# State-space recurrence, GRU and experts on one core: limbs loaded in six transfers, loop bodies of eighteen periods, and a norm whose root is taken by logarithm and exponential

## The chip, the cores and the metric

The kernel is one program on one core of one Trainium2 chip. The metric is the device time of one execution in microseconds, the median of several runs. The engines are TensorE (PE; its weight loads are PEld), VectorE (DVE), ScalarE (ACT), GpSimd (POOL) and SyncE (SP, which here only issues DMA transfers).

## What is computed

The input `x` is 64 sequences of 750 steps of 64 features, in float32. Three parts follow one another:

```python
def _ssm_layer(x, A_log, Dp, W_dbc, W_dt, b_dt):
    A = -jnp.exp(A_log)
    dbc = jnp.einsum('ble,ce->blc', x, W_dbc)
    delta, Bm, Cm = jnp.split(dbc, [DT_RANK, DT_RANK + N_STATE], axis=-1)
    delta = jax.nn.softplus(jnp.einsum('blr,er->ble', delta, W_dt) + b_dt)
    dA = jnp.exp(delta[..., None] * A)
    dBx = (delta * x)[..., None] * Bm[:, :, None, :]
    # h[t] = dA[t] * h[t-1] + dBx[t], by a scan
    y = jnp.einsum('blen,bln->ble', hs, Cm)
    return y + Dp * x
# three layers; between layers two neighbouring steps are averaged: 750, 375, 187 steps
h = ssm(x)
h = h + gru(layernorm(h))      # dense + gelu, then a GRU over 187 steps
h = h + experts(layernorm(h))  # 8 experts, top 2
def _layernorm(x, axis=-1, eps=1e-05):
    m = jnp.mean(x, axis=axis, keepdims=True)
    v = jnp.var(x, axis=axis, keepdims=True)
    return (x - m) / jnp.sqrt(v + eps)
```

## The kernel before

The recurrence (`ssm`) works in chunks of five steps (T = 5): 150, 75 and 38 chunks for the three layers, 263 in all. One *period* handles one chunk and is software-pipelined: in period p TensorE makes the products of chunk p and the broadcasts of delta for chunk p + 1, the projections of chunk p + 2 are prepared, and the output of chunk p − 1 is reduced. Each engine has its own instruction stream; all order between them is by semaphores written by hand.

In one period GpSimd runs ten multiplies (L341, half a step each): the state times dA. VectorE adds dBx to each (L398) and in every second one first multiplies B in (L394). The product delta x comes to TensorE as three bfloat16 *limbs*, whose sum is the float32 value: `products` (L529) multiplies `ub` (limbs as weights) by `ua` (limbs as moving data) over 72 rows of the partition axis, L541, and in every second half step `sel` by `rdx`, L544. `delta_broadcast` (L602) multiplies `al` by `row`, and ScalarE takes its exponential (L511) into the state's buffer.

SP issues all transfers of a period in one order. `store_y` (L269) has five issues; `load_x` has one in layer 0, and `load_y` in layers 1 and 2 has six (L216, L217). `limbs_in` loads the limbs of chunk p + 1 from DRAM: two issues for `ub` (L254), eight for `ua` (L259), one for `rdx` (L261). From layer 1 on `store_x` adds one. `limbs_out` stores the limbs of chunk p + 2 when VectorE has made them (`s_p2`), in four issues (L236 to L238), waits for `ud` to land, loads `row` in three (L243), and stores `uad` (L245). TensorE starts the products of a chunk when all `ub` and `ua` transfers are in: `s_um` at `PRODUCTS` for each use of that buffer, 16 a transfer.

`plan` (L121) says which periods are a loop and which are straight code. A loop body is six periods: periods 2 to 145 in 24 passes (layer 0), 152 to 217 in 11 (layer 1), 227 to 256 in 5 (layer 2). All others are straight code. Each engine runs `Fori` over its own copy of the body, with wait values computed from the pass number; `thirds` and `halves` count uses of buffers that come back every third and every second chunk.

ScalarE's function tables are loaded where an activation needs another table than the one that is loaded; the one ahead of the recurrence is named by hand:

```python
act.preload_act_table_set("natural_log_exp_and_others")
```

The tail has, in this order, the first norm (`norm("t")`), a dense layer with gelu, the GRU (sigmoid and tanh), the second norm (`norm("t2")`), routing and experts. A norm has twelve groups of 512 columns. Per group: TensorE averages by a product with `ones` (L1063), VectorE centers (L854; in the first norm it also adds the skip, L848), ScalarE squares (L979), TensorE averages the squares (L1068), ScalarE takes the root (`root`, L986), VectorE inverts it (L860) and multiplies (L862) in `scale`. ScalarE does the root of group i and then the square of group i + 1.

Of the kernel before, what the change touches and what calls it, by code (L numbers as in the profile page):

```python
# [7 lines left out]
ACT = mybir.ActivationFunctionType  # L8


HALF = 64
PAIRS = 32
T = 5
# [9 lines left out]
GROUPS = [(q, (0, 3, 6, 9, 12, 14)[m], (3, 3, 3, 3, 2, 2)[m]) for m in range(6) for q in range(4)]  # L23
STEPS = len(GROUPS)
LIMB9 = range(9)
ROW_PARTS, ROW_STEPS = ((0, 3), (3, 9), (9, 16)), (0, 4, 12)
YG = 4

# [12 lines left out]
def ssm(nc, io):  # L41

    ctx = ExitStack()
    with ctx:
# [6 lines left out]
        def sem(name):  # L51
# [15 lines left out]
        ua = [sb(f"ua{k}", [128, 4, T * 4, HALF], BF16) for k in range(2)]  # L67
        ub = [sb(f"ub{k}", [128, 2, HALF, T * 4], BF16) for k in range(2)]
# [32 lines left out]
        uad = nc.dram_tensor("uad", [2, 2, 3, 4, T * 4, HALF], BF16, kind="Internal").ap()  # L101
# [4 lines left out]
        S = {n: sem(n) for n in (  # L106
            "s_const s_w0 s_w1 s_ea s_at s_as s_az s_ai s_al s_wb s_xq s_ud s_ux s_rdx0 s_rdx1 s_bt s_m s_dt s_q0 s_q1 s_q2 s_ua s_xt0 s_xt1 s_xt2 s_yl s_xp s_tr s_xo s_xs s_xin s_x1s s_zb s_za s_rz s_zl s_dl s_dd s_p0 "
            "s_r1 s_p1 s_p2 s_us s_row00 s_row01 s_row02 s_row10 s_row11 s_row12 s_um0 s_um1 s_cp s_cz s_db s_exp s_dxb s_u s_h s_c s_ev s_y").split()}
# [4 lines left out]
        block = ctx.enter_context(nc.Block())  # L113
        NCONST = 8 * 16
        ZEROED = 7
        PRODUCTS = 10 * 16
        Z, B_, C_ = 0, 1, 2

        turn = [0]

        def plan():  # L121

            out = [("one", p) for p in (-3, -2, -1, 0, 1)]
            for l in range(3):
                a, b = FIRST[l] + 2, FIRST[l] + CHUNKS[l] - 4
                if l == 2:
                    b -= 1
                n = (b - a + 1) // 6
                out.append(("loop", a, n))
                nxt = FIRST[l + 1] + 2 if l < 2 else TOTAL + 2  # L130
                out += [("one", p) for p in range(a + 6 * n, nxt)]
            return out

        def run(eng, period):

            def layers(p):
                return [layer_of(g) if 0 <= g < TOTAL else None for g in range(p - 1, p + 4)]
            for item in plan():
                if item[0] == "one":
                    p = item[1]  # L140
                    turn[0] = 0
                    period(p, p % 3, layers(p), p)
                else:
                    _, a, n = item
                    with eng.Fori(0, n) as i:
                        turn[0] = i
                        for j in range(6):
                            period(i * 6 + (a + j), (a + j) % 3, layers(a + j), a + j)

        def wait(eng, s, value, least):  # L150

# [6 lines left out]

        def thirds(c, c0):

            return turn[0] * 2 + (c0 // 3 + 1)

        def halves(c, c0):

            return turn[0] * 3 + (c0 // 2 + 1)

        def half_step(v, t, f):

# [3 lines left out]
        def _(sp):  # L172
# [74 lines left out]
            def limbs_in(c, c0):  # L247

                k, free, there = c0 % 2, snap(sp, c * SLOTS - SLOTS), snap(sp, c * 16 + 16)
                wait(sp, S["s_dxb"], free, (c0 - 1) * SLOTS)  # L250
                sp.wait_ge(S["s_us"], there)
                for b in range(2):
                    src = ubd[k].rearrange("l x (b n) g -> b (l x) (n g)", b=2)[b].unsqueeze(0).broadcast_to([3, 12, HALF * T * 4])
                    sp.dma_start(ub[k][b:72:2, b, :, :], src).then_inc(s_um[k], 16)  # L254
                sp.wait_ge(S["s_ua"], there)
                for x in range(4):
                    for b in range(2):
                        src = uad[k, b, :, x].rearrange("l g e -> l (g e)").unsqueeze(1).broadcast_to([3, 3, HALF * T * 4])
                        sp.dma_start(ua[k][2 * x + b:72:8, x, :, :], src).then_inc(s_um[k], 16)  # L259
                sp.wait_ge(S["s_ux"], there)  # L260
                sp.dma_start(rdx[k][0:24, :, :], ux[k].rearrange("l (r e) x -> (l r) (e x)", e=16)).then_inc(s_rdx[k], 16)  # L261

# [372 lines left out]
def tail(nc, io):  # L635

    ctx = ExitStack()
    with ctx:
# [191 lines left out]
        def _(dve):  # L830
# [25 lines left out]

            def scale(pre):
                def body(i, k, i0):
                    dve.wait_ge(S[pre + "_sd"], i + 1)
                    nc.vector.reciprocal(sd[k][:], sd[k][:]).then_inc(S[pre + "_rs"], 1)  # L860
                    dve.wait_ge(S[pre + "_rs"], i + 1)
                    nc.vector.tensor_tensor(xT[:, cols(i)], xT[:, cols(i)], sd[k][:], ALU.mult).then_inc(S[pre + "_xn"], 1)  # L862
                return body
# [106 lines left out]
        @block.scalar  # L970
        def _(act):
            act.wait_ge(S["t_c"], NC_)
            act.wait_ge(S["t_z"], 7)

            def square(pre):
                def body(i, k, i0):
                    act.wait_ge(S[pre + "_xc"], i + 1)
                    wait(act, pre + "_var", i - 1, i0 - 1)
                    nc.scalar.activation(sq[k][:], xT[:, cols(i)], ACT.Square).then_inc(S[pre + "_sq"], 1)  # L979
                return body  # L980

            def root(pre):
                def body(i, k, i0):
                    act.wait_ge(S[pre + "_var"], i + 1)
                    wait(act, pre + "_xn", i - 1, i0 - 1)
                    nc.scalar.activation(sd[k][:], bank[4 + k][:], ACT.Sqrt, bias=eps[:, 0:1]).then_inc(S[pre + "_sd"], 1)  # L986
                return body

            def norm(pre):
                square(pre)(0, 0, 0)  # L990

                def both(i, k, i0):
                    root(pre)(i, k, i0)
                    square(pre)(i + 1, 1 - k, i0 + 1)
                run2(act, NG - 1, both)
                root(pre)(NG - 1, (NG - 1) % 2, NG - 1)

            act.wait_ge(S["t_c"], NC_)
            norm("t")
            act.wait_ge(S["t_w"], 4)  # L1000

            def gelu(i, k, i0):
                for b in range(2):
                    act.wait_ge(S["t_h1"], i * 2 + (b + 1))
                    at = bass.ds(i * (GS * SEQS), GS * SEQS)
                    nc.scalar.activation(hg[:, at].rearrange("p (s b n) -> p s b n", s=GS, b=2)[:, :, b, :],
                                         bank[2 * k + b][:, 0:GN].rearrange("p (s n) -> p s n", s=GS), ACT.Gelu, bias=b1[:, 0:1]).then_inc(S["t_gel"], 1)
            run2(act, GC, gelu)

            def gru(i, k, i0):  # L1010
                for s in range(GS):
                    m = i * GS + s
                    g_ps = bank[2 + (s + k) % 2]
                    act.wait_ge(S["t_pg"], m + 1)
                    nc.scalar.activation(rt[HALF:128], g_ps[HALF:128, 0:SEQS], ACT.Sigmoid, bias=brz[HALF:128, 0:1]).then_inc(S["t_rz"], 1)
                    wait(act, "t_n2", m, i0 * GS + s)
                    nc.scalar.activation(zt[:], g_ps[0:HALF, 0:SEQS], ACT.Sigmoid, bias=brz[0:HALF, 0:1]).then_inc(S["t_gz"], 1)
                    act.wait_ge(S["t_rn"], m + 1)
                    nc.scalar.activation(nt[:], un[HALF:128], ACT.Tanh).then_inc(S["t_nt"], 1)  # L1019
                    if i0 > 0 and s in (2, 4):  # L1020
                        state_out(i - 1, 1 - k, i0 - 1, s // 4)

            def state_out(i, k, i0, b):

                act.wait_ge(S["t_hs"], (i + 1) * GS)
                wait(act, "t_h4", i, i0)
                nc.scalar.activation(hx[HALF * b:HALF * b + HALF], hs[k][:, :, PAIRS * b:PAIRS * b + PAIRS], ACT.Copy).then_inc(S["t_hc"], 1)  # L1027

            run2(act, GC, gru)
            for b in range(2):  # L1030
                state_out(GC - 1, 0, GC - 1, b)

            norm("t2")
            act.wait_ge(S["t_lg"], 1)
            nc.scalar.activation(pr[:], pr[:], ACT.Exp).then_inc(S["t_ex"], 1)

            def experts(i, k, i0):
                for b in range(2):
                    for m in range(4):
                        n = i * 8 + (b * 4 + m)  # L1040
                        act.wait_ge(S["t_e1"], n + 1)
                        if m == 0:
                            wait(act, "t_ps", (i * 2 + (b - 1)) * TILES, (i0 * 2 + b - 1) * TILES)
                        nc.scalar.activation(he[b][:, m, :], bank[m % 2][:], ACT.Gelu, bias=eb1[:, m:m + 1]).then_inc(S["t_eg"], 1)
            run2(act, NG, experts)
# [197 lines left out]
```

## Time and profile before

| what | value |
| --- | --- |
| median of 3 runs | 7409.08 us (7395.01 to 7424.6) |
| profiled execution, its own time | 7387.87 us |
| its span, first to last instruction | 7386.1 us |
| mean granted TensorE clock | 0.893 of full |
| busy: PE, DVE, ACT, POOL | 79%, 80%, 65%, 84% of the span |
| recurrence | to about 6460 us of the span |
| first norm, GRU, second norm, routing and experts | about 6500, 6590, 7057 and 7117 us on |

Engines' busy times are sums over the span. Releasers are inferred from semaphore events; "issue" is time in which an engine waited for nothing that the profile shows. SPq is the queue that SP issues to. L numbers are lines of the kernel.

### The profile page before, as it was taken

To read this page: it belongs to the slowest core of one execution; us is meant where nothing else is said; L and a number is where in the kernel's file an instruction comes from. 1 tells how busy PE (TensorE), PEld (TensorE's weight loads), DVE (VectorE), ACT (ScalarE), POOL (GpSimd) and SP (SyncE) were. 2 spreads that over 40 slices of the span, in tenths; PEclk is the share of its full clock that TensorE was granted. 3 is DMA by queue.
4 is the path that set the end of the run, shared out by engine and by line. 5 is a ranking of instruction groups with operands and counts; after the bars stand their busy time and mean duration, and the time that the engine had idled before them with its cause. 6 is when DMAs were issued, how large, how long until landed. Compare 5 with 4: busy or idle time off the path is not lost. (4 is left out here: it accounts for less than half of the span.)

```text
span 7386.1 us, 167923 instructions
## 1 busy us (share of the span) xinstructions
PE 5818.7 (79%) x49385; PEld 3493.5 (47%) x49385; DVE 5901.6 (80%) x7664; ACT 4773.4 (65%) x11190; POOL 6179.8 (84%) x2677
## 2 busy tenths in 40 slices
PE   5887777877778777777777787777778778768879
PEld 3444444444444444444444444444444444436645
DVE  5888888888888888888888888888888888755578
ACT  5767766776777677677666676676667667533322
POOL 6999999999999999999999999999999999900000
PEclk9999999999999999999999998999999988965569
DMA  3222222222222222222333333333333333210000
GB/s 92 55 55 54 55 56 54 55 55 56 54 54 55 56 56 54 55 56 56 73 66 66 66 66 66 66 66 66 67 79 67 67 65 66 50 38 0 0 3 15
DMA packets 1411686, 406.21 MB, mean 55 GB/s; under 512 B 1220833, under 2 KB 1346804, under 8 KB 1410053
## 3 DMA queue, kind: packets, MB, share of 16 engines
q1 hardware_dynamic: 1410821, 395.12, 23.6%
q8 instruction: 488, 8.00, 0.5%
q14 instruction: 377, 3.09, 0.1%
HBM read 273.38 MB, written 121.48 MB: 53 GB/s over the span
## 5 line engine op out<-in xcount | busy, mean ns | idle before, releaser
L341 POOL TENSOR_TENSOR h<-h 128x1024 f32<-128x1024 f32 x2624 | 6126.1, 2379 | 249.9 <-DVE h L398 211.7
L511 ACT ACTIVATE h<-psD 128x480 f32<-128x480 f32 (+1 forms) x6312 | 3483.5, 592 | 1513.9 <-PE psD L602 1433.5
L398 DVE TENSOR_TENSOR h<-h,psX 128x1024 f32<-128x1024 f32 x2630 | 3200.0, 1220 | 1033.5 <-POOL h L341 689.8
L602 PE MATMUL psD<-row,al 128*128 128x160 bf16 x16832 | 2011.2, 243 | 758.2 <-ACT h L511 609.8
L602 PEld LDWEIGHTS psD<-row,al 128*128 128x128 bf16 x16832 | 1324.4, 101 | 1406.7 <-ACT h L511 1108.2
L614 PE MATMUL psC<-h,cz 128*32 128x320 f32 x16832 | 1659.6, 468 | 6.8 <-DVE h L398 4.0
L394 DVE TENSOR_TENSOR psX<-psX,bt 128x1024 f32<-128x1024 f32 x1315 | 1610.1, 1224 | 17.5 <-PE psX L544 16.7
L544 PE MATMUL psX<-rdx,sel 128*128 128x256 bf16 x5260 | 866.4, 288 | 541.8 <-DVE h L398 393.3
L544 PEld LDWEIGHTS psX<-rdx,sel 128*128 128x128 bf16 x5260 | 416.5, 99 | 1222.6 <-issue 759.3
L541 PE MATMUL psX<-ua,ub 128*128 128x256 bf16 x5260 | 874.7, 290 | 43.7 <-DVE h L398 30.6
L541 PEld LDWEIGHTS psX<-ua,ub 128*128 128x128 bf16 x5260 | 597.9, 151 | 495.7 <-issue 240.5
L519 ACT ACTIVATE ysb<-psC 128x320 f32<-128x320 f32 x1052 | 461.5, 439 | 61.3 <-PE psC L614 26.7
L819 POOL TENSOR_TENSOR hT<-hx,hT 128x352 f32 (+1 forms) x17 | 15.8, 929 | 575.8 <-ACT hx L1027 575.8
L614 PEld LDWEIGHTS psC<-h,cz 128*32 128x32 f32 x16832 | 339.6, 110 | 307.7 <-issue 46.2
L826 POOL TENSOR_TENSOR hcp<-hT,xnT 128x512 f32 (+1 forms) x12 | 15.3, 1274 | 274.1 <-PE bank L1155 260.7
L453 ACT ACTIVATE xin<-xin 128x160 f32<-128x160 f32 x113 | 38.0, 336 | 302.4 <-DVE xin L413 249.3
L887 DVE SCALAR_TENSOR_TENSOR un<-bank,bn,rt 64x64 f32<-64x64 f32 x187 | 54.4, 291 | 177.7 <-PE bank L1118 152.8
L571 PE MATMUL psS<-xin,wbd 128*128 128x160 f32 x526 | 165.8, 407 | 27.6 <-DMA xin<-xT_in 24.4
L479 ACT ACTIVATE zt<-psS,bd,wdt 128x160 f32<-128x160 f32 x263 | 127.5, 485 | 86.4 <-PE psS L572 84.7
L560 PE MATMUL psS<-xin,wbd 128*128 128x160 f32 x526 | 180.1, 438 | 3.8 <-DVE xin L413 2.6
L471 ACT ACTIVATE cz<-psS 64x160 f32<-64x160 f32 x526 | 172.2, 327 | 15.0 <-PE psS L560 3.5
L1117 PE MATMUL bank<-zn,whh 128*128 128x64 f32 x374 | 123.0, 432 | 70.9 <-DVE zn L895 70.9
(132 smaller groups left out, 4329.5 us busy)
## 6 DMA issues: line engine op xcount, KB each, us to landing
ub<-ubd SPq DMA_DIRECT2D x526, 90.0 KB
ua<-uad SPq DMA_DIRECT2D x2104, 22.5 KB
row<-ud SPq DMA_DIRECT2D x263, 157.5 KB
row<-ud SPq DMA_DIRECT2D x263, 135.0 KB
ud<-d SPq DMA_DIRECT2D x526, 60.0 KB, 1.9
y<-ysb SPq DMA_DIRECT2D x1315, 16.0 KB, 2.5
yld<-y SPq DMA_DIRECT2D x450, 40.0 KB
row<-ud SPq DMA_DIRECT2D x263, 67.5 KB
```

Source lines behind the costliest of these rows:

```text
L341: nc.gpsimd.tensor_tensor(now, now, before, ALU.mult).then_inc(S["s_u"], 1)
L394: nc.vector.tensor_tensor(spread, spread, b_t, ALU.mult).then_inc(S["s_m"], 1)
L398: nc.vector.tensor_tensor(now, now, new, ALU.add).then_inc(S["s_h"], 1)
L471: nc.scalar.activation(cz[kc][h, :, 0:3:2, 8 * b:8 * b + T].rearrange("p (x a) h t -> p x a h t", a=2), psS[h, zone].rearrange("p (x t a h ...
L511: nc.scalar.activation(hb[ke][:, :, :, :, e0:e0 + ne].rearrange("p a t x e -> p (a t x) e"), psD[i % 2][:, 0:ne * COLS].rearrange("p (e c) ...
L519: nc.scalar.activation(ysb[:, g, :], psC[:, 0:T * HALF], ACT.Copy).then_inc(S["s_ev"], 1)
L541: last = nc.tensor.matmul(out, ub[k][:, :, :, g].rearrange("p b n -> p (b n)"), ua[k][:, :, g, :], start=True, stop=True)
L544: last = nc.tensor.matmul(psX[:, s % 2, j // 2, 256 * (j % 2):256 * (j % 2) + 256], sel[:, j, :], one, start=True, stop=True)
L560: nc.tensor.matmul(psS[:, zone], wbd[:, C_ + ls[1] % 2, :], xin[k][:], start=True, stop=True).then_inc(S["s_cp"], 1)
L571: nc.tensor.matmul(psS[:, zone], wbd[:, Z, :], xin[kx][:], start=True, stop=True)
L602: last = nc.tensor.matmul(psD[i % 2][:, v * COLS:(v + 1) * COLS], al[:, 16 * q + j + v, :], row[k][:, j + v, :], start=True, stop=True)
L614: last = nc.tensor.matmul(psC[32 * j:32 * j + 32, 0:T * HALF], czv[:, 4 * g + j, 16 * h:16 * h + 32], hb[k][:, 2 * g + j // 2, :, 2 * (j % ...
```

## The change

Three things change. `limbs_in` loads `ua` in four transfers instead of eight: each takes both batches b at once. To allow it the 72 rows are put in another order, row 36 b + (rest) in place of 2 (rest) + b, in `ub` and `ua` alike; the values and the bytes are the same, and `PRODUCTS` is six transfers instead of ten. The loop body is `PERIODS` = 18 periods instead of six; `plan`, `thirds` and `halves` follow, and what doesn't fill a pass becomes straight code. In the tail's two norms ScalarE takes ln(v + eps) and then exp(−0.5 ·) in place of the square root, each with its semaphore, and VectorE's reciprocal goes.

```diff
--- before.py
+++ after.py
@@ -23,6 +23,7 @@
 GROUPS = [(q, (0, 3, 6, 9, 12, 14)[m], (3, 3, 3, 3, 2, 2)[m]) for m in range(6) for q in range(4)]
 STEPS = len(GROUPS)
 LIMB9 = range(9)
+PERIODS = 18
 ROW_PARTS, ROW_STEPS = ((0, 3), (3, 9), (9, 16)), (0, 4, 12)
 YG = 4
 
@@ -113,7 +114,7 @@
         block = ctx.enter_context(nc.Block())
         NCONST = 8 * 16
         ZEROED = 7
-        PRODUCTS = 10 * 16
+        PRODUCTS = 6 * 16
         Z, B_, C_ = 0, 1, 2
 
         turn = [0]
@@ -125,10 +126,10 @@
                 a, b = FIRST[l] + 2, FIRST[l] + CHUNKS[l] - 4
                 if l == 2:
                     b -= 1
-                n = (b - a + 1) // 6
+                n = (b - a + 1) // PERIODS
                 out.append(("loop", a, n))
                 nxt = FIRST[l + 1] + 2 if l < 2 else TOTAL + 2
-                out += [("one", p) for p in range(a + 6 * n, nxt)]
+                out += [("one", p) for p in range(a + PERIODS * n, nxt)]
             return out
 
         def run(eng, period):
@@ -144,8 +145,8 @@
                     _, a, n = item
                     with eng.Fori(0, n) as i:
                         turn[0] = i
-                        for j in range(6):
-                            period(i * 6 + (a + j), (a + j) % 3, layers(a + j), a + j)
+                        for j in range(PERIODS):
+                            period(i * PERIODS + (a + j), (a + j) % 3, layers(a + j), a + j)
 
         def wait(eng, s, value, least):
 
@@ -158,11 +159,11 @@
 
         def thirds(c, c0):
 
-            return turn[0] * 2 + (c0 // 3 + 1)
+            return turn[0] * (PERIODS // 3) + (c0 // 3 + 1)
 
         def halves(c, c0):
 
-            return turn[0] * 3 + (c0 // 2 + 1)
+            return turn[0] * (PERIODS // 2) + (c0 // 2 + 1)
 
         def half_step(v, t, f):
 
@@ -251,12 +252,11 @@
                 sp.wait_ge(S["s_us"], there)
                 for b in range(2):
                     src = ubd[k].rearrange("l x (b n) g -> b (l x) (n g)", b=2)[b].unsqueeze(0).broadcast_to([3, 12, HALF * T * 4])
-                    sp.dma_start(ub[k][b:72:2, b, :, :], src).then_inc(s_um[k], 16)
+                    sp.dma_start(ub[k][36 * b:36 * b + 36, b, :, :], src).then_inc(s_um[k], 16)
                 sp.wait_ge(S["s_ua"], there)
                 for x in range(4):
-                    for b in range(2):
-                        src = uad[k, b, :, x].rearrange("l g e -> l (g e)").unsqueeze(1).broadcast_to([3, 3, HALF * T * 4])
-                        sp.dma_start(ua[k][2 * x + b:72:8, x, :, :], src).then_inc(s_um[k], 16)
+                    src = uad[k, :, :, x].rearrange("b l g e -> (b l) (g e)").unsqueeze(1).broadcast_to([6, 3, HALF * T * 4])
+                    sp.dma_start(ua[k][x:72:4, x, :, :], src).then_inc(s_um[k], 16)
                 sp.wait_ge(S["s_ux"], there)
                 sp.dma_start(rdx[k][0:24, :, :], ux[k].rearrange("l (r e) x -> (l r) (e x)", e=16)).then_inc(s_rdx[k], 16)
 
@@ -856,8 +856,6 @@
 
             def scale(pre):
                 def body(i, k, i0):
-                    dve.wait_ge(S[pre + "_sd"], i + 1)
-                    nc.vector.reciprocal(sd[k][:], sd[k][:]).then_inc(S[pre + "_rs"], 1)
                     dve.wait_ge(S[pre + "_rs"], i + 1)
                     nc.vector.tensor_tensor(xT[:, cols(i)], xT[:, cols(i)], sd[k][:], ALU.mult).then_inc(S[pre + "_xn"], 1)
                 return body
@@ -983,7 +981,9 @@
                 def body(i, k, i0):
                     act.wait_ge(S[pre + "_var"], i + 1)
                     wait(act, pre + "_xn", i - 1, i0 - 1)
-                    nc.scalar.activation(sd[k][:], bank[4 + k][:], ACT.Sqrt, bias=eps[:, 0:1]).then_inc(S[pre + "_sd"], 1)
+                    nc.scalar.activation(sd[k][:], bank[4 + k][:], ACT.Ln, bias=eps[:, 0:1]).then_inc(S[pre + "_sd"], 1)
+                    act.wait_ge(S[pre + "_sd"], i + 1)
+                    nc.scalar.activation(sd[k][:], sd[k][:], ACT.Exp, scale=-0.5).then_inc(S[pre + "_rs"], 1)
                 return body
 
             def norm(pre):
```

## Rows read from the trace of the kernel before

**Rows 1.** Groups of instructions, whole run: count | busy us, mean ns | idle before, releaser.

```profile
L341 POOL TENSOR_TENSOR h<-h 128x1024 f32<-128x1024 f32 x2624 | 6126.1, 2379 | 249.9 <-DVE h L398 211.7 <-ACT h L511 36.4
...
L398 DVE TENSOR_TENSOR h<-h,psX 128x1024 f32<-128x1024 f32 x2630 | 3200.0, 1220 | 1033.5 <-POOL h L341 689.8 <-PE psX L541 260.3 <-PE psX L544 29.4
...
L860 DVE RECIPROCAL sd<-sd 128x512 f32<-128x512 f32 x24 | 80.3, 3346 | 2.7 <-ACT sd L986 2.7
```

**Rows 2.** L341 alone by stretch: from:to length, GpSimd busy (x count), clock, DMA share, GB/s.

```profile
259.00:3542.80 3283.80, 3219.14 (x1382) 0.94 0.24 55
3496.20:3612.60 116.40, 116.40 (x51) 0.96 0.28 62
3691.90:5333.10 1641.20, 1542.26 (x661) 0.92 0.31 66
5333.10:5405.80 72.70, 69.97 (x31) 0.91 0.33 71
5555.40:6301.30 745.90, 701.64 (x302) 0.90 0.31 66
```

**Rows 3.** Busy us by engine (PE, PEld, DVE, ACT, POOL), then granted clock, in single periods.

```profile
949.10:972.40 23.30, 18.97 (x175) 11.19 (x175) 19.65 (x23) 16.78 (x39) 23.30 (x12) 0.93 0.23 56
972.40:998.20 25.80, 19.46 (x172) 11.23 (x170) 19.94 (x23) 16.75 (x39) 23.36 (x12) 0.87 0.23 53
4137.30:4166.00 28.70, 19.71 (x175) 11.22 (x174) 20.80 (x26) 17.15 (x40) 23.43 (x12) 0.82 0.31 68
```

**Rows 4.** Order of time, TensorE, at a loop's jump back in layer 0.

```profile
976.13 0.66 PE L541 MATMUL psX<-ua,ub 128*128 128x256 bf16 x4
980.60 1.03 PE L544 MATMUL psX<-rdx,sel 128*128 128x256 bf16 x4 [3.81 <-issue]
```

**Rows 5.** Waits of the whole run: us in total, times, longest us.

```profile
PE psX L544 <- issue: 136.9, 37, 4.7
...
ACT xin L453 <- issue: 53.1, 11, 5.8
...
PE psX L541 <- DMA ua<-uad: 6.3, 1, 6.3
```

**Rows 6.** Waits of SP's queue, layer 0, 259.0 to 3542.8.

```profile
SPq L236 <- DVE d L432: 636.8, 138, 5.2
SPq L153 <- PE psS L560: 92.3, 94, 2.6
```

**Rows 7.** Waits of SP's queue, layer 1, 3691.9 to 5333.1.

```profile
SPq L243 <- DMA ud<-d: 25.2, 29, 2.2
```

**Rows 8.** Waits of SP's queue, layer 2, 5555.4 to 6301.3.

```profile
SPq L243 <- DMA ud<-d: 5.5, 3, 3.0
```

**Rows 9.** Order of time, SP's queue, in layer 1.

```profile
3828.37 1.52 SPq L254 DMA_DIRECT2D ub<-ubd  x2
3829.93 5.73 SPq L259 DMA_DIRECT2D ua<-uad  x8
```

**Rows 10.** Busy us by engine in the two norms, columns as in rows 3.

```profile
6505.80:6566.20 60.40, 34.50 (x73) 13.55 (x72) 59.45 (x43) 14.37 (x22) 0.00 (x0) 0.75 0.10 29
7062.80:7117.30 54.50, 31.14 (x41) 9.40 (x40) 53.52 (x34) 15.69 (x24) 2.54 (x2) 0.68 0.00 0
```

**Rows 11.** Order of time, ScalarE, first norm.

```profile
6505.10 0.69 ACT L986 ACTIVATE sd<-bank,eps 128x512 f32<-128x512 f32 x1 [0.38 <-PE bank L1068]
6505.69 0.62 ACT L979 ACTIVATE sq<-xnT 128x512 f32<-128x512 f32 x1
6507.52 0.69 ACT L986 ACTIVATE sd<-bank,eps 128x512 f32<-128x512 f32 x1 [1.22 <-PE bank L1068]
```

**Rows 12.** Order of time, TensorE, second norm, a variance product.

```profile
7105.50 2.07 PE L1068 MATMUL bank<-sq,ones 128*128 128x512 f32 x2 [0.92 <-ACT sq L979]
```

**Rows 13.** Table loads of ScalarE by line, whole run.

```profile
L986 ACT ACT_TABLE_LOAD x2 | 2.6, 1283 | 0.0
L440 ACT ACT_TABLE_LOAD x1 | 1.3, 1283 | 0.8 <-PEq L1236 0.8
```

## The prediction

> **What bounds the kernel now.** I read the costliest lines first. The recurrence spends its time in one GpSimd multiply (L341): 2,624 of them, 2.38 us each while running, with VectorE's add behind each [rows 1]. The end of the chain of waits lies in the tail, so the recurrence has to be read by its own rhythm: ten multiplies are one period, and I cut the trace at period starts. Five periods in straight code without a transfer or branch out of the ordinary take 116.4 us, GpSimd busy for all of it: 23.28 us a period [rows 2]. That is the floor, and nothing in the change touches it. What the change can win is what lies above it:
>
> - Layer 0, the stretch from 259.0 to 3542.8: 138 periods, 3283.8 − 138 × 23.28 = 71.2 us above the floor.
> - Layer 1, 3691.9 to 5333.1: 66 periods, 1641.2 − 1536.5 = 104.7 us.
> - Layer 2, 5555.4 to 6301.3: 30 periods, 745.9 − 698.4 = 47.5 us.
> - Three straight periods at 5333.1: 72.7 − 69.8 = 2.9 us [rows 2].
>
> (The counts in the rows are one or two higher where a multiply is cut by a window's edge.)
>
> Where does it come from? One period in six, the first of a loop pass, is long: 25.8 us in layer 0 where the one before it took 23.3, and 28.7 us in layer 1 [rows 3]. Inside it TensorE stands still between its last products at 976.13 (0.66 us long) and the next at 980.60, and the releaser is "issue": it waited for no semaphore [rows 4]. Over the whole run that entry stands 37 times with 136.9 us, 3.7 us each [rows 5]. The loops make 24, 11 and 5 passes, so they jump back 23 + 10 + 4 = 37 times. So each jump back costs TensorE 3.7 us in which it has no instructions, and the granted clock is lower in that period (0.87 and 0.82 against 0.93) [rows 3]. ScalarE has such holes too: 53.1 us in 11 places, 4.8 us each, in front of L453 [rows 5]. The Trainium skill, page "Runtime: NRT & Kernel Launch", section "Instruction fetch mechanics", says that a taken branch whose target is outside the current two blocks of instructions stalls until the target is fetched; the 37 entries agree.
>
> The second source is SP's queue. In layer 0 SP waits 636.8 us for VectorE's limbs and 92.3 us for the first product of a chunk over 138 periods, 5.3 us a period: it has slack [rows 6]. In layer 1 its longest wait is 25.2 us in 29 places, under 0.5 us a period, and in layer 2 5.5 us, 0.2 a period [rows 7, 8]. There SP issues transfers nearly without pause, some 24.87 − 0.4 = 24.5 us a period in layer 1 and 24.86 − 0.2 = 24.7 in layer 2, which is over 23.28. SP is the slower ring there.
>
> **The change, part by part.**
>
> *Four transfers in place of eight.* The eight issues of L259 take 5.73 us; the two of L254, which write 36 rows each, take 1.52 [rows 9]. The new ones write 18 rows each, so one costs between 0.716 and 0.76 us plus 0.04 between issues; I take 0.79, by the larger neighbour: 4 × 0.79 = 3.2. SP loses about 2.6 us a period: 24.5 becomes 21.9 in layer 1 and 24.7 becomes 22.1 in layer 2, both under 23.28. SP stops being the bound, with 1.2 to 1.4 us of slack; what is next is GpSimd. In layer 0 it is worth nothing, since SP waits there anyway. Bytes, product and contraction rows stay the same. The other order of rows is only where they land; I cost it at nothing. TensorE waited for `ua` once, for 6.3 us, and never again [rows 5], so there is cover, and the last issue now ends 2.6 us earlier.
>
> *Eighteen periods in a pass.* Passes: (146 − 2 + 1) // 18 = 8 in layer 0, 70 // 18 = 3 in layer 1, 32 // 18 = 1 in layer 2. Jumps back: 7 + 2 + 0 = 9 in place of 37; layers 1 and 2 get 12 more straight periods each. The price of a jump in layer 0 is 71.2 / 23 = 3.1 us. That price isn't safe for the long body: GpSimd, VectorE and SP show no hole at a jump now, and three times as many instructions may give each the hole that TensorE (3.7) and ScalarE (4.8) have. GpSimd is the bound, so its own would count, partly under TensorE's. Bounds of a jump in layer 0: 3.1 and 3.1 + 4.8 = 7.9; I take 4.5, as TensorE's hole (from 976.8) begins some 4 us after GpSimd's own boundary (972.4) and what follows it would overlap. The section of the Trainium skill named above gives most engines a buffer of two blocks of 256 instructions each; by that rule a body of eighteen periods is past it on the engines with many instructions a period, while GpSimd's, 180 multiplies and their waits, would still fit, and the price moves toward the upper bound with the number of engines that are past it. Layer 0 then keeps 7 × 4.5 = 31.5 and saves 39.7 us (16 to 49).
>
> In layer 1 a jump costs 28.7 − 23.3 = 5.4 us now; with the same 1.4 more, two cost 13.6. I leave 0.15 us in each of the other 64 periods for ripples (9.6). Saved: 104.7 − 23.2 = 81.5. In layer 2 no jump is left; with 0.2 in each of 30 periods, 47.5 − 6 = 41.5. The straight periods at 5333.1, late by SP, give 2.9. If SP were not relieved, layer 1 would save only 8 × 5.4 = 43 and layer 2 only 4 × 3.1 = 12.
>
> *The root.* In both norms VectorE is busy 59.45 of 60.4 and 53.52 of 54.5 us [rows 10], and 40 of each are twelve reciprocals of 3.346 us [rows 1]. Now VectorE's share of a group is about 2.0 us, and the ring is ScalarE's and TensorE's: the first activation, the second, the square of the next group, the variance product, the first again. From rows: 0.69 and 0.03 of hand-over; 0.60 to the next start; from the start of a square to that of the next root 6507.52 − 6505.69 = 1.83 at the full clock [rows 11], and with the product at 2.07 us [rows 12], which is TensorE at the lower of its levels, 0.62 + 0.05 + 2.07 + 0.05 = 2.8. So 3.15 to 4.1 us a group; in the first norm TensorE's queue also holds means and transposes and at 1.2 GHz could fill the present 5.3. The granted clock is 0.75 and 0.68 here [rows 10]; I take 4.0 for the first norm. First norm: 11 × 4.0 + 0.72 + 0.63 + 0.69 = 46.0, from the start of the first root at 6505.1 [rows 11] to 6551; it ends at 6566.2 now [rows 10]: −15 us (−24 to −2).
>
> The second norm hangs on table loads. The trace has 1.28 us for one [rows 13]. The kernel names by hand the table with both logarithm and exponential ahead of the recurrence, and it serves all 263 periods with one load at L440. It still holds at the first norm, so nothing is loaded there. Before the second norm sigmoid and tanh have replaced it, and no line names it again. Whether the automatic load picks the table with both is not shown by any row. Either there is one load (as L986 has now), or each logarithm and each exponential loads its own: 24. I take 24, since a load is what the recurrence uses to avoid just that. The load ahead of the exponential lies bare in the ring, 1.29; the one ahead of the logarithm hides under the variance product, or follows it: 0 to 1.28. Ring: 0.71 + 1.29 + 0.60 + (1.83 to 2.8) + (0 to 1.28) = 4.4 to 6.7 us; middle 5.4: 11 × 5.4 + 3.4 = 62.8 against 54.5 + 0.7 now: +8 us (−3 to +22).
>
> **Sum.** −39.7 − 81.5 − 41.5 − 2.9 − 15 + 8 = −172.6 us. The profiled execution took 7387.87 us as a whole (span 7386.1), so its like would take 7215; it lies 21 us under the median of the three runs. Set against that median: 7409 − 172 = 7237 us.
>
> **Rivals.**
>
> 1. *SP isn't relieved* (issues of 18 rows cost more than the bounds, or landings and not issues hold layers 1 and 2). For it: in layer 1 the longest SP wait is for the landing of `ud`; against it: 0.5 us a period. Saved: 39.7 + 43 + 12 + 15 − 8 = 102: 7307 us.
> 2. *One table load in the second norm.* The ring is then 3.15 to 4.1, say 3.6: 11 × 3.6 + 2.1 = 42 against 55: −13 in place of +8, all else as forecast: 7216 us. The Trainium skill, page "ScalarE: Activation LUTs", section "Table sets: the hidden batching unit", states that ln followed by exp needs one load because one set has both. By that page this case is the rule; here it waits on which set is picked.
> 3. *The long bodies make every engine wait at a jump.* Holes of GpSimd, VectorE, SP and TensorE one behind another, 4 × 3.7 to 4.8, say 15 us at each of 9 jumps, 135 in place of 45: 7327 us. For it: two engines with the longest code have such holes; against: they would have to add up.
> 4. *Slower: `ua` lands too late.* Half as many transfers, twice as large, into rows of another stride. Cover is there up to the point where `ua` lands after the first products of its chunk; beyond it each of 263 periods grows by the excess. 0.8 us over the point takes 210 us: 7447 us. Nothing but the one early wait speaks for it.
>
> **Chances.** Forecast 0.60; one load 0.20; SP not relieved 0.09; holes added up 0.07; late `ua` 0.04. The bounds of the terms in the forecast case: least saved 16 + 60 + 30 + 2 − 22 = 86, most 49 + 95 + 47 + 3 + 24 + 3 = 221. Not all fall on one side; I take 7175 to 7320, which holds both middle cases and rivals 1 and 2. About 0.5% (37 us) is what a measurement of this kernel can tell from no change. All cases but the last are faster by over that; one in three of the last lands within it, and the lower end of rival 3 may: faster 0.94, within 0.03, slower 0.03.
>
> **What would show it.** Nine entries of TensorE waiting for issue at L544 in place of 37. SP waiting for VectorE (L236) over 1 us a period in layers 1 and 2, and layer 1 near 23.6 us a period. GpSimd holes at its own period boundary at the nine jumps would show that price. Four issues of L259 a period at 0.72 to 0.76 us. In the second norm, 24 table loads or one; in both, no reciprocal at L860 and VectorE far from full. Wrong would be the forecast if TensorE waits for `ua` in every period, if SP still never waits in layer 1, or if a jump costs 10 us and more.

## The result and the profile after

| | median us | runs |
| --- | --- | --- |
| before | 7406.09 (7395.01 to 7424.6) | 4 |
| changed | 7204.99 (7200.79 to 7207.29) | 4 |

The ratio is 0.9723, with a 95% interval of 0.9704 to 0.9742: 201 us faster, where 172 were forecast. The profiled execution took 7200.79 us with a span of 7199.0, 187.1 us less than the span before. In the groups of instructions (count, busy us, mean ns, idle before by releaser), GpSimd's multiply is as long as it was and stands idle 87.5 us in place of 249.9 [rows 1]. The reciprocal has no line any more; L860 is now the multiply behind it.

```profile
L341 POOL TENSOR_TENSOR h<-h 128x1024 f32<-128x1024 f32 x2624 | 6115.7, 2377 | 87.5 <-DVE h L398 50.2 <-issue 22.7 <-ACT h L511 13.7
...
L398 DVE TENSOR_TENSOR h<-h,psX 128x1024 f32<-128x1024 f32 x2630 | 3205.0, 1220 | 922.3 <-POOL h L341 739.5 <-PE psX L541 81.9 <-PE psX L544 39.8
...
L860 DVE TENSOR_TENSOR xnT<-xnT,sd 128x512 f32 (+1 forms) x24 | 16.6, 692 | 66.6 <-ACT sd L986 66.6
```

L341 alone, in the same stretches of the recurrence as [rows 2]: length, GpSimd's busy time and count, then granted clock, DMA share, GB/s. The periods are the same ones; only their times have moved.

```profile
256.50:3511.50 3255.00, 3215.64 (x1381) 0.94 0.24 56
3465.00:3581.40 116.40, 116.40 (x51) 0.97 0.28 62
3658.70:5208.10 1549.40, 1538.53 (x662) 0.96 0.33 70
5208.10:5278.00 69.90, 69.90 (x31) 0.98 0.33 70
5429.50:6131.20 701.70, 699.17 (x301) 0.95 0.33 70
```

The second row is the floor, 116.4 us for five periods (23.28 each), to the tenth what it was. Layer 0 (138 periods) went from 3283.8 to 3255.0, layer 1 (66) from 1641.2 to 1549.4, layer 2 (30) from 745.9 to 701.7. What the floor leaves over is 42.4, 12.9 and 3.3 us, where it was 71.2, 104.7 and 47.5. The waits of the whole run (us, times, longest) show the jumps back:

```profile
PE psX L544 <- issue: 30.8, 9, 3.9
...
POOL h L341 <- issue: 22.7, 6, 4.0
...
ACT xin L453 <- issue: 9.6, 2, 5.0
...
PE psX L541 <- DMA ua<-uad: 4.6, 1, 4.6
```

TensorE stands without instructions 9 times in place of 37 [rows 5], and GpSimd, which never did before, 6 times for 3.8 us. All six are in layer 0, at six of its seven jumps back; at the two jumps of layer 1 GpSimd has none. One such place of the changed kernel in order of time, GpSimd alone (start, length, engine and line, count, idle before with its releaser):

```profile
935.66 30.37 POOL L341 TENSOR_TENSOR h<-h 128x1024 f32<-128x1024 f32 x13
970.00 21.00 POOL L341 TENSOR_TENSOR h<-h 128x1024 f32<-128x1024 f32 x9 [3.98 <-issue]
```

The same place, TensorE alone:

```profile
965.26 0.66 PE L541 MATMUL psX<-ua,ub 128*128 128x256 bf16 x4
968.99 1.03 PE L544 MATMUL psX<-rdx,sel 128*128 128x256 bf16 x4 [3.08 <-issue]
```

GpSimd's hole lies from 966.0 to 970.0, TensorE's from 965.9 to 969.0: they overlap, so GpSimd, which bounds the recurrence, pays about once. The period takes 27.3 us where the one of [rows 3] took 25.8.

SP's queue in layer 1 of the changed kernel, its waits alone (us, times, longest):

```profile
SPq L237 <- DVE d L432: 125.8, 63, 4.2
SPq L244 <- DMA ud<-d: 13.1, 15, 3.1
```

And in layer 2:

```profile
SPq L237 <- DVE d L432: 108.0, 30, 4.1
```

It now waits for VectorE's limbs in 63 of 66 and in all 30 periods, 125.8 and 108.0 us. Before, its longest waits there were 25.2 and 5.5 us in all, for the landing of `ud` [rows 7, 8]. One issue of `ua` has a median of 722 ns by the trace of that line (679 before), and four of them take 2.9 to 3.0 us of the queue.

The two norms (busy us of PE, PEld, DVE, ACT, POOL, then granted clock), from the first root to the last multiply, against [rows 10]:

```profile
6335.00:6372.10 37.10, 25.92 (x74) 9.88 (x73) 20.19 (x31) 21.52 (x35) 0.00 (x0) 0.96 0.17 50
6867.80:6930.60 62.80, 30.83 (x43) 9.30 (x41) 14.27 (x22) 51.02 (x58) 2.53 (x2) 0.74 0.00 0
```

VectorE has gone from full to about half and to a quarter. In the second norm ScalarE is busy 51 of 62.8 us, and its table loads by line show with what:

```profile
L984 ACT ACT_TABLE_LOAD x12 | 15.4, 1283 | 6.5 <-PE bank L1068 6.4
L986 ACT ACT_TABLE_LOAD x12 | 15.4, 1283 | 0.2
```

In order of time, ScalarE, two groups of the second norm:

```profile
6876.76 1.28 ACT L984 ACT_TABLE_LOAD   x1 [1.35 <-PE bank L1068]
6878.06 0.69 ACT L984 ACTIVATE sd<-bank,eps 128x512 f32<-128x512 f32 x1
6878.76 1.28 ACT L986 ACT_TABLE_LOAD   x1
6880.06 0.63 ACT L986 ACTIVATE sd<-sd 128x512 f32<-128x512 f32 x1
6880.59 0.61 ACT L977 ACTIVATE sq<-xnT 128x512 f32 x1
6881.22 1.28 ACT L984 ACT_TABLE_LOAD   x1
6883.37 0.69 ACT L984 ACTIVATE sd<-bank,eps 128x512 f32<-128x512 f32 x1 [0.86 <-PE bank L1068]
```

### The profile page after: what moved, and what is told of

Same layout as the page of the kernel before. It is cut to its first block and busy times, and to the rows that moved or that the text cites. A ratio compares the mean times of both kernels' runs of the same rounds, so it can differ in the third digit from the quotient of the medians.

```text
span 7199.0 us, 161083 instructions
## 1 busy us (share of the span) xinstructions
PE 5736.6 (80%) x49385; PEld 3446.2 (48%) x49385; DVE 5805.7 (81%) x7640; ACT 4797.9 (67%) x11235; POOL 6169.2 (86%) x2677
## 5 line engine op out<-in xcount | busy, mean ns | idle before, releaser
L341 POOL TENSOR_TENSOR h<-h 128x1024 f32<-128x1024 f32 x2624 | 6115.7, 2377 | 87.5 <-DVE h L398 50.2
L602 PE MATMUL psD<-row,al 128*128 128x160 bf16 x16832 | 1990.6, 240 | 667.0 <-ACT h L511 617.0
L544 PE MATMUL psX<-rdx,sel 128*128 128x256 bf16 x5260 | 863.0, 287 | 531.7 <-DVE h L398 485.5
L544 PEld LDWEIGHTS psX<-rdx,sel 128*128 128x128 bf16 x5260 | 415.0, 98 | 1216.3 <-issue 679.9
L1015 ACT ACTIVATE rt<-bank,brz 64x64 f32<-64x64 f32 x187 | 57.7, 308 | 187.1 <-PE bank L1117 187.1
L560 PE MATMUL psS<-xin,wbd 128*128 128x160 f32 x526 | 172.0, 420 | 10.4 <-DVE xin L413 6.7
L1044 ACT ACTIVATE he<-bank,eb 128x512 f32<-128x512 f32 x96 | 65.9, 687 | 162.8 <-PE bank L1140 162.8
```

Of the source, the lines that this page charges most:

```text
L341: nc.gpsimd.tensor_tensor(now, now, before, ALU.mult).then_inc(S["s_u"], 1)
L544: last = nc.tensor.matmul(psX[:, s % 2, j // 2, 256 * (j % 2):256 * (j % 2) + 256], sel[:, j, :], one, start=True, stop=True)
L560: nc.tensor.matmul(psS[:, zone], wbd[:, C_ + ls[1] % 2, :], xin[k][:], start=True, stop=True).then_inc(S["s_cp"], 1)
L602: last = nc.tensor.matmul(psD[i % 2][:, v * COLS:(v + 1) * COLS], al[:, 16 * q + j + v, :], row[k][:, j + v, :], start=True, stop=True)
```

## The experiments

Each is compared with the kernel before on the same chip; times are medians of four runs or more. Before stood at 7401.31 us in the first four (13 runs) and at 7396.15 in the last four (7 runs). The median of before differs by up to 10 us between these two sets and the one of the result, so a smaller difference between medians of two sets says nothing. The stretches per layer, in us, come from one profiled execution each.

| run | us | ratio, 95% interval | layer 0 | layer 1 | layer 2 |
| --- | --- | --- | --- | --- | --- |
| before | | | 3283.8 | 1641.2 | 745.9 |
| changed | 7204.99 | 0.9723, 0.9704 to 0.9742 | 3255.0 | 1549.4 | 701.7 |
| four transfers alone | 7304.43 | 0.9866, 0.9849 to 0.9882 | 3296.7 | 1593.2 | 711.4 |
| eighteen periods alone | 7290.71 | 0.9853, 0.9837 to 0.987 | 3253.1 | 1618.3 | 702.3 |
| root alone | 7386.35 | 0.9976, 0.9967 to 0.9986 | 3289.6 | 1643.0 | 748.5 |
| changed, table named | 7179.11 | 0.97, 0.9684 to 0.9716 | | | |
| changed, eight transfers | 7276.41 | 0.9839, 0.9822 to 0.9855 | | 1620.6 | 702.1 |
| changed, twelve periods | 7210.93 | 0.9749, 0.9733 to 0.9765 | 3256.6 | 1556.1 | 704.9 |
| straight, table named | 7144.0 | 0.9657, 0.9641 to 0.9673 | 3232.3 | 1544.1 | 702.3 |
| straight, eight, named | 7142.04 | 0.9658, 0.9641 to 0.9674 | 3229.3 | 1542.3 | 699.9 |

Layer 0 of three kernels with the same bodies of six (before, four transfers, root) spans 3284 to 3297 us, so a difference of 13 us in it, by itself, says nothing.

**Four transfers alone.** On the kernel before (main lines of the edit):

```diff
-        PRODUCTS = 10 * 16
+        PRODUCTS = 6 * 16
-                    sp.dma_start(ub[k][b:72:2, b, :, :], src).then_inc(s_um[k], 16)
+                    sp.dma_start(ub[k][36 * b:36 * b + 36, b, :, :], src).then_inc(s_um[k], 16)
-                    for b in range(2):
-                        sp.dma_start(ua[k][2 * x + b:72:8, x, :, :], src).then_inc(s_um[k], 16)
+                    sp.dma_start(ua[k][x:72:4, x, :, :], src).then_inc(s_um[k], 16)
```

> The kernel before with the limbs of delta x in four transfers (and the other order of rows) alone; loop bodies of six periods, square root and reciprocal as before. Theory (SP's queue holds layers 1 and 2): SP's work falls by 2.6 us a period to about 22; what is left above 23.28 us a period in layer 1 are ten jumps back at 5.4 us and ripples, so layer 1 saves about 41 us of its 104.7, layer 2 about 30 of its 47.5, layer 0 nothing: about 7330 us, TensorE waits for issue at L544 37 times as before. Rival (jumps back are the whole of what lies above the floor, SP only looks busy): no change, 7406 us, and SP's idle time is all that grows.

Measured: 7304.43 us, 97 less than before. Layer 1 saved 48 us (41 expected), layer 2 34.5 (30), layer 0 nothing. The spans of the two profiled executions differ by 75.6 us; the medians differ by 21 more, as the profiled execution of before was 13 us under its median and this run's 8 over. TensorE's waits for issue at its products have 35 entries (37 expected). The rival said no change and falls. SP's waits in layer 1 of this run:

```profile
SPq L236 <- DVE d L431: 124.4, 66, 4.0
```

That is 124.4 us in 66 periods, where [rows 7] had 25.2 as the longest entry: SP was the bound there, and the four issues less relieved it.

**Eighteen periods alone.** On the kernel before (main lines of the edit):

```diff
+PERIODS = 18
-                n = (b - a + 1) // 6
+                n = (b - a + 1) // PERIODS
-            return turn[0] * 2 + (c0 // 3 + 1)
+            return turn[0] * (PERIODS // 3) + (c0 // 3 + 1)
```

> The kernel before with loop bodies of eighteen periods alone; eight transfers and the old root. Theory: layer 0 saves the 29 us that it saved in the changed kernel; layers 1 and 2 stay at SP's own pace of 24.4 to 24.7 us a period and save at most 30 and 8 us: about 7345 us. Rival (the jumps are the cause): the recurrence saves nearly all of its 171 us, 7235 us, with layer 1 near 23.5 us a period.

Measured: 7290.71 us, 111 less, where I had said 56. Layer 1 was right: 1618.3 us are 24.5 a period, SP's own pace, 23 us saved. Layer 0 was right too (30.7). Layer 2 wasn't: 702.3 us are 23.4 a period with all eight transfers, as good as the changed kernel. One pass of eighteen and straight code fill layer 2, and SP is not late there. The reason shows in SP's queue in order of time. A period of layer 1 in the loop, in this run (rows between are left out):

```profile
4029.90 3.74 SPq L270 DMA_DIRECT2D y<-ysb  x5
4034.00 1.93 SPq L217 DMA_DIRECT2D yld<-y  x2
...
4041.24 5.73 SPq L260 DMA_DIRECT2D ua<-uad  x8
```

And a period of layer 2 of the same run:

```profile
5642.81 3.19 SPq L270 DMA_DIRECT2D y<-ysb  x5
5646.12 1.70 SPq L217 DMA_DIRECT2D yld<-y  x2
...
5652.33 5.74 SPq L260 DMA_DIRECT2D ua<-uad  x8
```

As many issues, other pace: five stores of y take 3.74 us in the looped layer and 3.19 here, and between the start of y and that of `ua` lie 11.34 us there (4029.90 to 4041.24) and 9.52 here (5642.81 to 5652.33), 1.8 us less. The layer isn't the reason. Layer 1 of the same run has straight periods too, behind its three passes, and one of them reads:

```profile
5209.62 3.18 SPq L270 DMA_DIRECT2D y<-ysb  x5
...
5219.47 5.74 SPq L260 DMA_DIRECT2D ua<-uad  x8
```

That is 9.85 us from y to `ua`, as in layer 2. GpSimd's multiplies in the 54 looped and in the 12 straight periods of layer 1 of this run (columns as in [rows 2]):

```profile
3658.60:4994.00 1335.40, 1262.36 (x541) 0.91 0.31 66
4994.00:5276.90 282.90, 279.97 (x122) 0.95 0.33 70
```

So a looped period takes 24.7 us and a straight one 23.6 with the same eight transfers. In straight code the addresses are plain numbers when the program is built; in a loop they depend on the pass number and are worked out for each issue (`snap` in the kernel), which fits the gaps between the issues. That the single pass of layer 2 is built with constants too is taken from its times, and no run separates the arithmetic from other costs of a loop on SP: this reason is argued, the two paces are shown.

**The root alone.** Both bodies of the diff's last part on the kernel before.

> The kernel before with the root by logarithm and exponential alone. Theory: the first norm falls from 61 to 37 us, the second rises from 55 to 63 us with 24 table loads, and the recurrence does not move: 16 us less, 7390 us. Rival (a faster norm makes TensorE's clock lower in the GRU behind it, which gives it back): no change or slower, seen as a longer GRU than 496 us.

Measured: 7386.35 us, 15 less (16 expected); the interval of the ratio is clear of 1. The first norm took 36.6 us and the second 65.0, from the first root to the last multiply. From the end of the first norm to the second one's first root it is 496.3 us, where it was 496.0, so the rival, a slower GRU, falls. The recurrence moved by no more than its scatter, and the trace has 12 and 12 table loads at the two lines, as in the changed kernel.

**The table named.** On the changed kernel:

```diff
+            act.preload_act_table_set("natural_log_exp_and_others")
             norm("t2")
```

> The changed kernel with one line more: the table that has both logarithm and exponential is named by hand ahead of the second norm. Theory (the 24 table loads stand in the ring of logarithm, exponential, square and variance): one load is left, a group takes 3.2 to 3.6 us in place of 5.2, the second norm falls from 63 to 37 to 42 us: 7182 us, 21 to 26 less than the changed kernel. Rival (TensorE at its lower clock or VectorE holds the second norm): under 10 us less.

Measured: 7179.11 us by its median, 26 under the changed kernel; the spans of the two profiles differ by 24 (7199.0 and 7175.0). ScalarE in the second norm, in order of time:

```profile
6868.42 0.69 ACT L984 ACTIVATE sd<-bank,eps 128x512 f32<-128x512 f32 x1 [1.86 <-PE bank L1069]
6869.14 0.63 ACT L986 ACTIVATE sd<-sd 128x512 f32<-128x512 f32 x1
6869.68 0.61 ACT L977 ACTIVATE sq<-xnT 128x512 f32<-128x512 f32 x1
6871.51 0.69 ACT L984 ACTIVATE sd<-bank,eps 128x512 f32<-128x512 f32 x1 [1.22 <-PE bank L1069]
```

One group takes 3.09 us (6868.42 to 6871.51), the next 3.24, in place of 5.3 with the loads (6878.06 to 6883.37 above). The norm takes 37.3 us in place of 62.7, and of the 24 loads one is left, at the named line. The rival had TensorE's clock or VectorE hold the norm and falls.

**Eight transfers into the new order of rows.** On the changed kernel (the lines that it adds):

```diff
+        PRODUCTS = 10 * 16
+                    for b in range(2):
+                        src = uad[k, b, :, x].rearrange("l g e -> l (g e)").unsqueeze(1).broadcast_to([3, 3, HALF * T * 4])
+                        sp.dma_start(ua[k][36 * b + x:36 * b + 36:4, x, :, :], src).then_inc(s_um[k], 16)
```

> The changed kernel with eight transfers again, but into the new order of rows (bodies of eighteen periods and the new root stay). Theory (the number of issues counts, not where the rows lie): layer 1 goes back from 1549 to the 1618 us that it took in the run with long bodies alone and eight transfers into the old order, layer 2 stays at 702, layer 0 too: 7205 + 69 = 7274 us. Rival (the new order itself made the transfers quicker): layer 1 stays under 1580 us, 7205 to 7235.

Measured: 7276.41 us; layer 1 at 1620.6 us, within 3 us of the run with eight transfers into the old order (1618.3), and layer 2 at 702.1. Where the rows lie is worth nothing that can be seen; how many issues there are is worth 71 us, all of it in layer 1.

**Twelve periods.** On the changed kernel `PERIODS = 12`.

> The changed kernel with bodies of twelve periods: 11 + 4 + 1 = 16 jumps back in place of 9. Theory (the hole on GpSimd is there only when its body is longer than what it can keep; at eighteen periods the trace has it at 3.6 to 4.0 us, at six never): no waits for issue on GpSimd, a jump costs 3.4 to 3.7 us as at six, and layer 0's 138 periods take 3212.6 + 11 x 3.6 = 3252 us, no more than with 7 dearer jumps (3255). Rival (a jump costs the same 6.1 us at any length over six): 3212.6 + 67 = 3280 us and GpSimd holes at most of the jumps. Whole: 7215 by the theory, 7250 by the rival.

Measured: 7210.93 us. TensorE waits for issue 16 times, as counted:

```profile
PE psX L544 <- issue: 52.9, 16, 3.7
```

and GpSimd has no such entry at all. Layer 0 takes 3256.6 us, as long as at eighteen (3255.0) with four more jumps. The rival (3280, and holes on GpSimd) falls; the theory's 3252 is near, but its price of 3.6 us counted as a jump what isn't one. Of the 44.0 us above the floor the straight code of the next run keeps 19.7 with no jump at all, so a jump in layer 0 costs (71.2 − 19.7) / 23 = 2.2 us at six periods, (44.0 − 19.7) / 11 = 2.2 at twelve and (42.4 − 19.7) / 7 = 3.2 at eighteen. The two other kernels with bodies of six give 2.5 and 2.8, the other one with eighteen 3.0, so the sums alone would be weak evidence; the holes on GpSimd, which only the kernels with bodies of eighteen have, bear them out. Over the whole run the ratios of twelve and eighteen lie 0.26% apart with intervals that overlap, so the choice between the two isn't settled.

**No loop at all, the table named.** On the run with the table named, `PERIODS = 600`, and a loop is made only where there is a full pass.

```diff
-PERIODS = 18
+PERIODS = 600
-                out.append(("loop", a, n))
+                if n:
+                    out.append(("loop", a, n))
```

> The changed kernel with no loop in the recurrence at all, and the second norm's table named by hand. Theory: without a jump and without computed addresses layers 0 and 1 come down to 23.3 us a period; of the 42 us above the floor in layer 0 at most 10 are left and of the 13 in layer 1 at most 6, SP's y issues take 0.64 us in place of 0.75: 7179 - 32 - 7 = 7140 us, with no TensorE wait for issue at L544. Rival (straight code has to fetch more instructions and the queues fall behind): TensorE or SP waits for issue in many periods, and the time is 7179 us or more.

Measured: 7144.0 us (7140 expected), 35 less than with the table named and bodies of eighteen. TensorE's entry at L544 (L545 in this run) waiting for issue is gone. Layer 0 keeps 19.7 us above the floor where I allowed 10, layer 1 7.6 for the 6. The rival, code that can't be fetched fast enough, falls. SP's wait for the limbs in layer 1:

```profile
SPq L238 <- DVE d L433: 252.9, 66, 4.3
```

**No loop, eight transfers into the old order, the table named.** The last one with the first edit undone.

> As the run without a loop, but with the eight transfers and the old order of rows. Theory (constant addresses alone take 2 us a period off SP, so that eight transfers take it to about 22 us, under the floor): the same time as the run with four transfers within 10 us, both layers 1 and 2 at 23.3 to 23.5 us a period. Rival (four transfers are worth their 2.6 us whatever the addresses): layer 1 at 24 us a period or more, 50 us longer than the run with four.

Measured: 7142.04 us, 2 us from the run with four transfers and inside its range (7139.51 to 7148.38). SP in layer 1, in order of time:

```profile
4009.51 3.15 SPq L271 DMA_DIRECT2D y<-ysb  x5
4013.45 1.60 SPq L218 DMA_DIRECT2D yld<-y  x2
4015.11 0.61 SPq L219 DMA_DIRECT2D xprev<-xT_in  x1
...
4019.45 5.73 SPq L261 DMA_DIRECT2D ua<-uad  x8
```

The y stores take 3.15 us here. SP's wait for the limbs in layer 1 of this run:

```profile
SPq L238 <- DVE d L434: 79.1, 61, 1.8
```

It is 1.2 us a period against 3.8 with four transfers. The four issues still cost their 2.6 us a period, but of time in which SP would wait anyway. So in straight code the four transfers are worth nothing to the kernel: either remedy takes SP under 23.28 us a period. These two are the fastest of all that ran, 0.9658 (0.9641 to 0.9674) of before. Of the some 60 us by which they are under the changed kernel, 26 are the named table's.

## Why the prediction was right, point by point

**The bound and the floor.** Right: 23.28 us a period, in both traces. The counts of jumps (37 and 9) and of table loads (24) came out as worked out.

**SP's queue.** Right in layer 1, and shown from both sides: four transfers alone save 48 us, and eight put back cost 71. The issue of 18 rows has a median of 0.722 us, inside the bounds of 0.716 and 0.76; the 0.79 with its gap was a little dear. One step was incomplete: it had only fewer transfers relieve SP. The long body with its single pass in layer 2 did as much there: 43.6 us by eighteen periods alone, 34.5 by four transfers alone, 44.2 by both. The parts don't add up in either layer: in layer 1 48 + 23 = 71 alone and 92 together. With SP as the bound the long bodies saved 23 us there, with SP relieved 44 (1593.2 to 1549.4).

**The price of a jump.** Here a step failed. The prediction divided all 71.2 us above the floor in layer 0 by the 23 jumps, 3.1 each, though its own rows had a long period only 2.5 us over its neighbour (25.8 against 23.3). Straight code, which has no jump, still keeps 19.7 us. That term was put at nothing, and it stayed: layer 0 kept 42.4 us where the sum had 31.5, 19.7 of them without a jump and 3.2 for each of seven jumps, so 4.5 was too dear and not too cheap. The layer saved 28.8 in place of 39.7. That a long body makes a jump dearer in layer 0 was named and is borne out (3.0 and 3.2 at eighteen against 2.2 to 2.8 at six), and the run with twelve periods ties GpSimd's hole to the length. But by the buffer of two blocks that it took from the Trainium skill, page "Runtime: NRT & Kernel Launch", section "Instruction fetch mechanics", the prediction had GpSimd's code of eighteen periods still fit. GpSimd is the engine with six new holes, of 3.6 to 4.0 us, and the measurement decides. In layer 1 the same body has no such hole. There the sum had 6.8 us a jump; the layer kept 12.9 us in place of 23.2, straight code keeps 7.6, so each of the two jumps cost 2.7. It saved 91.8 where I had 81.5. Why GpSimd has the hole in one layer and not in the other, and why a jump in layer 1 costs 4.9 us with bodies of six ((1593.2 − 1544.1) / 10, four transfers alone), stays open. Layer 2 saved 44.2 (41.5), the three periods 2.8 (2.9).

**The norms.** The first: 37.1 us from root to last multiply where I had 46.0. The ring was right and the clock wrong: I took 4.0 us a group, between 3.15 at the full clock and 4.1; the granted clock was 0.96 here after 0.75 [rows 10], and the ring ran at the lower bound. TensorE was busy 25.9 of 37.1 us where it had been 34.5 of 60.4, and the clock went up; that busier work caused it is argued, not shown. The second: 62.8 us, as worked out to the tenth, which is partly luck: the clock was 0.74 and the load ahead of the logarithm lay bare in some groups (6876.76, behind the variance) and hidden in others (6881.22, ahead of it). The page "ScalarE: Activation LUTs" of the Trainium skill, in its section on table sets, has one load for ln followed by exp. The trace differs: 24 loads came where nothing named the common table, and one where it was named.

**The sum.** The spans differ by 187.1 us and I had 172.6: 10.9 too much for layer 0; 10.3, 2.7 and 9.0 too little for layers 1 and 2 and the first norm; the rest, some 3 us, lies in stretches that I counted at nothing. That the recurrence came out so near is luck in part, as the errors in layers 0 and 1 nearly cancel. The medians differ by 201, as the profiled execution of before was 18 us under its median and that of the changed kernel 4. Of the rivals, the one table load did not come by itself; with the table named no load is left ahead of a root and the norm takes 37.3 us where the rival had 42; SP not relieved was refuted by its waits; of the holes added up GpSimd's and TensorE's exist but overlap; `ua` arrives late once, at the start, as before.

## What to carry to other kernels

Where a loop has an engine with little slack, read at the jump back who waits for issue, count those entries against the passes, and price the jump on the bound engine, by its long period against its neighbours and not by all that lies above the floor; a longer body can trade fewer jumps for holes on engines that had none. A queue that issues transfers all the time is a bound like any engine: fewer issues help, and so did straight code, probably by addresses that are known when the program is built, and once one of them has made enough slack the other is worth nothing. When a function is replaced by two others, look at which tables get loaded between them before counting the gain, and name the table that holds both.

## What the runs showed of the hardware that was not expected

- SP issues the same five stores in 3.74 us in a loop and in 3.18 in straight code of the same layer and run, and takes 11.34 and 9.85 us from the first store to the first `ua` of a period.
- GpSimd has holes of 3.8 us in the mean at six of seven jumps back of layer 0 with bodies of eighteen periods, none at the two of layer 1, and none anywhere with six or twelve.
- All 263 periods as straight code ran at 23.4 us a period in the measured stretches of layers 0 to 2, and neither TensorE's products nor GpSimd's multiplies waited for issue there.
- Without a line that names the common table, ScalarE took a table load of 1.28 us ahead of each of the second norm's 12 logarithms and 12 exponentials; with the line it took none between them.
